# The last two token tiles of the second batch are projected beside the first attention instead of before it

## The edit

Six of the eight tiles (`OPENED = 6`) go through the opening. Tiles 6 and 7, the last two of the second batch, are projected in steps 0 and 3 of the first attention, and their keys and queries are transposed in steps 3 and 6, in the three banks that the second batch's maxima use. Those maxima now go tile by tile in rising order, from tile 0 with its 128 keys to tile 3 with its 512, two heads at a time by a table of steps, where before a pair of wide tiles' heads came with each step, and a pair of tile 0's with every third. The small buffer of the rotation moves out of the arena, whose place the attention uses.

```diff
--- before.py
+++ after.py
@@ -46,30 +46,38 @@
 
 
 
+
 MAX_BANKS = 3
-TURN_AT = ((9, 3), (17, 2), (25, 1), (26, 0))
-MAX_STEPS = 27
+OPENED = 6
+PROJECT_AT = {6: 0, 7: 3}
+TURNED_STEP = {6: 3, 7: 6}
+AGAIN_AT = {0: 5, 1: 10, 2: 18, 3: 25}
+MAX_PAIRS = ((0, 0), (0, 0), (1, 0), (1, 0), (2, 0), (2, 0), (3, 0), (4, 1), (4, 1), (5, 0), (5, 1), (6, 1),
+             (7, 1), (8, 1), (9, 1), (9, 1), (10, 2), (11, 2), (12, 2), (13, 2), (14, 2), (14, 2), (15, 2), (15, 2), (16, 3), (16, 3),
+             (17, 3), (18, 3), (19, 3), (20, 3), (21, 3), (23, 3))
+MAX_STEPS = 26
 
 
 def max_beside_ops():
 
-    ops, narrow = [], 0
+    ops, done = [], {}
     for step in range(MAX_STEPS):
-        free = 2 - 2 * (step % 2)
-        if step < STEPS:
-            tile, n = TB - 1 - step // 8, step % 8
-            ops += [(step, "max", tile, 4 * (n // 2) + free + a) for a in range(2)]
-            if step % 3 == 2:
-                ops += [(step, "max", 0, 2 * narrow + a) for a in range(2)]
-                narrow += 1
-        ops += [(step, "turn", tile, None) for at, tile in TURN_AT if at == step]
+        ops += [(step, kind, c, None) for c in range(OPENED, NT) if PROJECT_AT[c] == step for kind in ("qk", "v")]
+        ops += [(step, kind, c, None) for c in range(OPENED, NT) if TURNED_STEP[c] == step for kind in ("keys", "queries")]
+        for at, tile in MAX_PAIRS:
+            if at == step:
+                free = 2 - 2 * (step % 2)
+                n = done[tile, free] = done.get((tile, free), -1) + 1
+                ops += [(step, "max", tile, 4 * n + free + a) for a in range(2)]
+        ops += [(step, "again", tile, None) for tile in range(TB) if AGAIN_AT[tile] == step]
     return ops
 
 
 BESIDE = max_beside_ops()
+FIRST_HEAD = {tile: min(k for k, op in enumerate(BESIDE) if op[1:3] == ("max", tile)) for tile in range(TB)}
 LAST_HEAD = {tile: max(k for k, op in enumerate(BESIDE) if op[1:3] == ("max", tile)) for tile in range(TB)}
 MAX_NO = [sum(op[1] == "max" for op in BESIDE[:k]) for k in range(len(BESIDE))]
-TURN_NO = [sum(op[1] == "turn" for op in BESIDE[:k]) for k in range(len(BESIDE))]
+AGAIN_NO = [sum(op[1] == "again" for op in BESIDE[:k]) for k in range(len(BESIDE))]
 
 OUT0, LN1, ADD1, NORM2, TURN1, INNER, EXPS, GATED, UP = 0, 6, 7, 11, 13, 17, 19, 22, 27
 LN3, ADD3, NORM4, TURN2, PREP = 28, 30, 33, 39, 41
@@ -162,9 +170,8 @@
     yield "parts", 1
     between = (((0, "turn", 1), (2, "parts", 2), (3, "qk", 3), (4, "v", 3)),
                ((0, "turn", 2), (1, "again", 0), (1, "parts", 3), (2, "qk", 4), (3, "v", 4), (5, "parts", 4), (6, "qk", 5)),
-               ((0, "v", 5), (0, "turn", 3), (1, "again", 1), (1, "parts", 5), (3, "turn", 4), (3, "qk", 6), (4, "v", 6),
-                (5, "parts", 6), (6, "turn", 5), (7, "qk", 7)),
-               ((0, "v", 7), (1, "again", 2), (1, "parts", 7), (2, "turn", 6), (4, "turn", 7)))
+               ((0, "v", 5), (0, "turn", 3), (1, "again", 1), (1, "parts", 5), (3, "turn", 4)),
+               ((0, "turn", 5), (1, "again", 2)))
     for i in range(TB):
         for pair in range(HEADS0 // 2):
             yield "pair", HEADS0 // 2 * i + pair
@@ -209,7 +216,7 @@
         QT = at("QT", base, [P, B, 8, S], f32r)
         KTr = at("KTr", base + 4 * 8192, [P, B, 8, S], f32r)
         PR = at("PR", base + 8 * 8192, [P, PSLOTS, 4, S], f32)
-        RT = arena[:, 4 * 4096:4 * 4096 + D]
+        RT = RB[:, 0:D]
 
         MASKQ = XN[:, TB:TB + 2, :].rearrange("p t c -> p (t c)")
         MSK = [XN[:, 2 * r:2 * r + 2, :].rearrange("p t c -> p (t c)") for r in range(2)]
@@ -638,9 +645,16 @@
                       allow_small_or_imprecise_dtypes=True)
             pool.iota(next_slot[:, :], [[1, 1]], base=1, channel_multiplier=P,
                       allow_small_or_imprecise_dtypes=True).then_inc(s_pool, 1)
-            for c in range(NT):
+            for c in range(OPENED):
                 pool.wait_ge(s_hi, c + 1)
                 low_parts(pool, *parts0(c))
+
+            def low_beside(step):
+
+                for c in range(OPENED, NT):
+                    if PROJECT_AT[c] + 2 == step:
+                        pool.wait_ge(s_hi, c + 1)
+                        low_parts(pool, *parts0(c))
 
             def keep_past(l, b, step):
 
@@ -665,6 +679,8 @@
 
             def attend(l, b, step):
 
+                if (l, b) == (0, 0):
+                    low_beside(step)
                 if step < STEPS:
                     keep_past(l, b, step)
 
@@ -757,6 +773,16 @@
                 nk = (i + 1) * P
                 pe.matmul(o[:, 0:nk], QT[row:row + 32, b, g, i * P:(i + 1) * P], KTr[row:row + 32, b, g, 0:nk],
                           start=True, stop=True).then_inc(s_mps, 1)
+
+            def turn_part(c, n, o):
+
+
+                b, i = divmod(c, TB)
+                pe.wait_ge(s_pad, c + 1)
+                src = QP0[:, b, i, :] if n else KP0[:, c % 2, :]
+                for g in range(4):
+                    mm = pe.transpose(o[:, g * P:(g + 1) * P], src[:, g * P:(g + 1) * P], ident[:, :])
+                mm.then_inc(s_tps, 1)
 
             def turn_again(b, i, o, no):
 
@@ -804,6 +830,8 @@
             def attend(l, b, step):
 
                 if step == 0 and l == 0 and b == 1:
+                    pe.wait_ge(s_tev, 2 * NT)
+                    pe.wait_ge(s_ve0, NT)
                     pe.wait_ge(s_rq, 2 * TB)
                 if step == 0 and l == 1:
                     pe.wait_ge(s_tev, 2 * NT + 2 * TB * (b + 1))
@@ -820,14 +848,30 @@
 
                 for k, kind, tile, head in max_ops(step):
                     if k >= MAX_BANKS:
-                        if BESIDE[k - MAX_BANKS][1] == "max":
+
+                        had, n = BESIDE[k - MAX_BANKS][1:3]
+                        if had == "max":
                             pe.wait_ge(s_mrd, len(MUNITS) + MAX_NO[k - MAX_BANKS] + 1)
+                        elif had == "again":
+                            pe.wait_ge(s_rq, TB + AGAIN_NO[k - MAX_BANKS] + 1)
+                        elif had == "qk":
+                            pe.wait_ge(s_qkve, n + 1)
+                        elif had == "v":
+                            pe.wait_ge(s_ve0, n + 1)
                         else:
-                            pe.wait_ge(s_rq, TB + TURN_NO[k - MAX_BANKS] + 1)
+                            pe.wait_ge(s_tev, 2 * n + (2 if had == "queries" else 1))
                     if kind == "max":
+                        if k == FIRST_HEAD[tile]:
+                            pe.wait_ge(s_tev, 2 * (TB + tile) + 2)
                         maxima(1, tile, head, max_bank(k))
+                    elif kind == "again":
+                        turn_again(1, tile, max_bank(k), AGAIN_NO[k])
+                    elif kind == "qk":
+                        project_qk(tile // TB, tile % TB, max_bank(k))
+                    elif kind == "v":
+                        project_v(tile // TB, tile % TB, max_bank(k))
                     else:
-                        turn_again(1, tile, max_bank(k), TURN_NO[k])
+                        turn_part(tile, 1 if kind == "queries" else 0, max_bank(k))
 
             def after0(b, step):
 
@@ -1004,6 +1048,8 @@
                     turned = n
                 if kind == "again":
                     pe.wait_ge(s_tev, 2 * turned + 1)
+                    if again:
+                        pe.wait_ge(s_rq, again)
                     turn_again(0, n, bank(6), n)
                     again = n + 1
                 if kind == "pair":
@@ -1018,9 +1064,9 @@
                         pe.wait_ge(s_mrd, 2 * (n - 1))
                     for m in (2 * n, 2 * n + 1):
                         maxima(0, *MUNITS[m], bank(m % 4))
-            pe.wait_ge(s_tev, 2 * NT)
-            pe.wait_ge(s_qkve, NT)
-            pe.wait_ge(s_ve0, NT)
+            pe.wait_ge(s_tev, 2 * OPENED)
+            pe.wait_ge(s_qkve, OPENED)
+            pe.wait_ge(s_ve0, OPENED)
             pe.wait_ge(s_const, 2)
             pe.wait_ge(s_w0, 64)
             pe.wait_ge(s_ld, 64)
@@ -1195,9 +1241,18 @@
                     did(sc.activation(NA, NA, ACT.Exp, scale=-1.0), s_na)
 
             def max_beside(step):
+                for c in range(OPENED, NT):
+                    if PROJECT_AT[c] + 1 == step:
+                        sc.wait_ge(s_ro, c + 1)
+                        sc.wait_ge(s_tps, 2 * (c - 1))
+                        high_parts(sc, did, settle, *parts0(c))
                 for k, kind, tile, head in max_ops(step):
-                    if kind == "turn":
-                        store_again(1, tile, max_bank(k), TURN_NO[k])
+                    if kind == "again":
+                        store_again(1, tile, max_bank(k), AGAIN_NO[k])
+                    if kind == "keys":
+                        store_padded(tile // TB, tile % TB, 2 * tile + 1, *tunits(0)[0], max_bank(k))
+                    if kind == "queries":
+                        store_padded(tile // TB, tile % TB, 2 * tile + 2, *tunits(0)[1], max_bank(k))
 
```

(12 more changed lines are left out.)

## The computation

```python
x = x + _layernorm(_L0_attn_ref(_layernorm(x), ...))
x = x + _layernorm(_L0_ffn_ref(_layernorm(x), ...))     # 8 experts, top 2
x = x + _layernorm(_L1_attn_ref(_layernorm(x), ...))    # differential attention
x = x + _layernorm(_L1_ffn_ref(_layernorm(x), ...))     # 64 experts, top 4, and 2 shared

def _L0_attn_ref(x, rms_w, wq, bq, wk, bk, wv, bv, wo, bo):
    residual = x
    xn = rms_norm(x, rms_w)
    q = apply_rope((xn @ wq + bq).reshape(B, S, NUM_HEADS, HEAD_DIM))
    k = apply_rope((xn @ wk + bk).reshape(B, S, NUM_HEADS, HEAD_DIM))
    v = (xn @ wv + bv).reshape(B, S, NUM_HEADS, HEAD_DIM)
    scores = jnp.einsum('bshd,bthd->bhst', q, k) / sqrt(HEAD_DIM)
    scores = jnp.where(causal, scores, -jnp.inf)
    probs = jax.nn.softmax(scores, axis=-1)
    out = jnp.einsum('bhst,bthd->bshd', probs, v).reshape(B, S, KEY_DIM)
    return out @ wo + bo + residual
```

## Where the time went without the edit

| what | value |
|---|---|
| median of 3 runs | 551.67 us (544.67 to 553.88) |
| the profiled execution's own time | 544.21 us |
| its span | 542.4 us |
| mean granted TensorE clock | 0.856 |

### Profiler output for the unedited kernel

The page is one execution under the profiler, slowest core; times in us unless marked ns, Lnnn a source line. Parts: engine busy times, 40 slices in busy tenths (PEclk is TensorE's granted clock), DMA queues, the critical chain, the costliest instruction groups (busy, mean ns, idle before and its releaser), DMA issues.

```text
span 542.4 us, 9045 instructions
## 1 busy us (share of the span) xinstructions
PE 426.7 (79%) x2742; PEld 282.4 (52%) x2742; DVE 321.8 (59%) x1049; ACT 258.0 (48%) x543; POOL 183.1 (34%) x297
## 2 busy tenths in 40 slices
PE   1878849989876686488779768897968999999970
PEld 1544424444533454454335534454537999999860
DVE  5768967554254647634324542616798666666758
ACT  2322334443476126456454665423175777777404
POOL 6111102221233203223121342200017777778870
PEclk9989955555988799879789897788887999999995
DMA  7791100000000000000000201049924666666632
GB/s 240 244 349 48 49 11 1 2 1 1 0 1 2 0 19 2 0 2 1 0 0 1 91 28 39 1 155 385 365 65 125 190 191 191 188 190 187 181 101 95
DMA packets 37754, 50.72 MB, mean 94 GB/s; under 512 B 3664, under 2 KB 29264, under 8 KB 37712
## 3 DMA queue, kind: packets, MB, share of 16 engines
q1 hardware_dynamic: 33104, 37.60, 20.6%
q0 software_dynamic: 4608, 12.59, 8.8%
HBM read 31.30 MB, written 18.87 MB: 93 GB/s over the span
## 4 chain that ended last, share of the span: by engine, by line
PE 63%; DVE 21%; ACT 7%; issue 7%; DMA 1%; POOL 0%; SPq 0%; DVEq 0%; POOLq 0%
PE PSUM L786 11%; PE PSUM L1110 11%; PE PSUM L1097 5%; PE PSUM L730 5%; PE PSUM L800 4%; PE PSUM L758 3%; PE PSUM L1088 3%; PE PSUM L924 3%; PE PSUM L951 3%; PE PSUM L736 2%; DVE st L1412 2%; PE PSUM L943 2%; PE PSUM L723 2%; PE PSUM L859 2%; ACT PR L1178 2%
## 5 line engine op out<-in xcount | busy, mean ns | idle before, releaser
L1178 ACT ACTIVATE PR<-PSUM 128x1024 f32<-128x1024 f32 (+1 forms) x96 | 81.5, 880 | 61.9 <-PE PSUM L800 61.6
L653 POOL TENSOR_SCALAR_AFFINE_SELECT PR<-PR 128x256 f32<-128x256 f32 x128 | 51.5, 418 | 163.6 <-ACT PR L1178 162.5
L1507 DVE CUSTOM_DVE_ANT_0 XN<-PSUM,XN 128x128 f32<-128x128 f32 (+3 forms) x128 | 56.0, 488 | 26.4 <-PE PSUM L758 26.0
L1110 PEld LDWEIGHTS PSUM<-QP,XT 128*128 128x128 f32 x512 | 68.6, 195 | 3.4 <-issue 0.2
L1110 PE MATMUL PSUM<-QP,XT 128*128 128x128 f32 x512 | 69.0, 279 | 0.0
L786 PE MATMUL PSUM<-PR,VA 128*32 128x256 f32 (+3 forms) x512 | 60.6, 569 | 8.8 <-DVE XT L1557 8.8
L800 PE MATMUL PSUM<-QT,KTr 32*128 32x384 f32 (+7 forms) x256 | 45.3, 431 | 13.6 <-ACT PR L1178 11.0
L758 PE MATMUL PSUM<-KTr,QT 32*128 32x128 f32 (+3 forms) x128 | 40.3, 531 | 12.1 <-DVE mx L1507 10.9
L800 PEld LDWEIGHTS PSUM<-QT,KTr 32*128 32x128 f32 (+1 forms) x256 | 24.2, 223 | 45.9 <-issue 26.1
L520 POOL TENSOR_TENSOR QP<-QK,QP 128x128 f32<-128x128 f32 (+1 forms) x16 | 9.8, 611 | 104.3 <-ACT KP L508 53.2
L686 POOL DMA_INDIRECT QP<-tokens,tok_of x24 | 23.9, 996 | 58.6 <-DVE tok_of L1828 51.6
(11 more groups left out here) (260 smaller groups left out, 785.6 us busy)
## 6 DMA issues: line engine op xcount, KB each, us to landing
expert_outputs<-PR SPq DMA_DIRECT2D x1, 8192.0 KB, 27.7
arena<-in_wgu SPq DMA_DIRECT2D x4, 2048.0 KB, 15.7
expert_outputs<-QP SPq DMA_DIRECT2D x64, 128.0 KB
arena<-in_wd SPq DMA_DIRECT2D x2, 2048.0 KB, 18.1
wq_sb<-in_wqkv SPq DMA_DIRECT2D x2, 768.0 KB, 5.3
X<-in_x SPq DMA_DIRECT2D x2, 512.0 KB, 4.3
QP<-in_wsgu SPq DMA_DIRECT2D x1, 1024.0 KB, 6.1
tokens<-XN SPq DMA_DIRECT2D x2, 512.0 KB, 6.7
```

The source lines that it names most:

```text
L653: ins = pool.affine_select(diag, diag, [[0, 2], [1, P]], ALU.is_ge, 0.0, base=0, channel_multiplier=-1)
L1110: mm = pe.matmul(bank(2 + 2 * part + r % 2)[:, 0:P], WB[:, r, w0:w0 + P], XGT[:, r, kt * P:(kt + 1) * P], start=(kt == 0), stop=(kt == KT ...
L1178: did(sc.activation(PR[:, n % PSLOTS, 2 * half:2 * half + 2, 0:WIDTH[chunk]], PSUM[:, 2 * half:2 * half + 2, 0:WIDTH[chunk]], ACT.Exp, sca ...
L1507: did(dv.tensor_tensor_reduce(MSK[m % 2][:, 0:nk], o[:, 0:nk], MASKQ[:, S - nk:S], op0=ALU.add, op1=ALU.max, scale=1.0, scalar=NEG, accum_ ...
```

## A guess before measuring

The prediction took VectorE to bound the opening towards its end and TensorE the first attention, at half clock. Gains of 5 us and 10 us, 15 less a little for ScalarE's copies, took 551.7 to about 537 us, between 525 and 555.

## On the chip

Change in run time: +2.0%.

The median went from 549.41 us to 558.97 us (10 runs each, on the same chip), a ratio of 1.0205 with an interval of 1.0165 to 1.0244. The forecast was 537 us, between 525 and 555. The changed kernel's times lie close together (557.5 to 560.9 us), those of the kernel before spread over 544.2 to 553.9 us. The profiled execution of the changed kernel took 558.31 us; that of the kernel before, 544.21 us, was one of its fastest, so the two traces lie 14 us apart where the medians lie 10 apart. A profile of a long execution of the kernel before is among the experiments. The ratios given with the experiments leave out executions of a slower state, with a lower granted clock, so a ratio can stand above 1 beside a lower median.

The account below looks back on a forecast made before the run.

Parts of the forecast that it names:

- this step of the forecast: First attention: 45 us with the moved work in it, in place of 55 us, so 10 us gained.
- Two tiles leave the opening, 5 us less: Opening: about 4.4 us of VectorE work leave the path, taken as 5 us with the waits for transposes.
- Dense stretches of projections raise the clock, and it stays full from then on: First attention, first and fourth steps: projection stretches of some 6 us at half clock bring full clock from then on.
- The rival of the forecast: First attention: pauses behind projections drop the clock; up to 17 us paid for 5 gained, about 563 us; slower by over 2%: 0.12.
- At full clock the attention's old 55 us become 28, and all of it with the moved work and some imperfect overlap 45: First attention: TensorE's 55 us become about 28, about 37 with the added 8.6; VectorE about 35; imperfect overlap gives 45.
- Part of the gain may be lost where later stages' clock shifts: Stages after the first attention: a shifted clock may cost part of the gain; no size given.

## Review

### Why the prediction was wrong

The main cause: the moved projections were put where TensorE sets the pace, at half clock, so the first attention became longer, 62.4 us in place of 55.0 in two profiles of the kernel before (51.1 in a third), where the forecast had it 10 us shorter. So this step of the forecast missed by 17 us, more than any other. The first of the attention's four groups of heads, which holds both tiles' projections, grew from 10.97 to 24.50 us. The two query and key projections (3.67 and 3.33 us), the two value projections (1.03 each) and one tile's transposes (0.60 and 0.66) are 10.3 us of that, and TensorE's new waits for VectorE's bias and values 3.0 us. With only TensorE's projections done a second time in the kernel before, and nothing else moved, that group grew by 11.75 us, the whole first attention by 8.2 us, and the kernel took 562.45 us instead of 549.4. With only the new order of the maxima it took 546.99 us, as before within its interval.

This alone does not make up the whole difference. The kernel took 9.6 us longer by the medians; opening and first attention together took 138.0 us, against 134.7, 139.7 and 131.6 us in three profiles of the kernel before: 3.3 us more, 1.6 less and 6.4 more. The second cause comes on top: the second batch's attention and what follows it up to the second block's, instructions that the change does not touch, ran at a granted clock of 0.75 and took 102.8 us, where the first two of those profiles show 92.4 us (0.89) and 99.1 us (0.79). With 24 transposes for nothing in that attention, which brought the clock back to 0.86, 7.6 of the 9.6 us were gone.

Point by point:

- Two tiles leave the opening, 5 us less: this held. The opening took 75.6 us, against 79.7 in one profile of the kernel before and 84.6 in another, and VectorE's busy time in it fell by 4.5 us (60.1 to 55.6), although TensorE's clock there was lower than in the first of them (0.85 against 0.91).
- Dense stretches of projections raise the clock, and it stays full from then on: the first half held, the second failed, and this is the step on which the forecast broke. The clock rose at 79.7 us, as the 3.67 us of projection were over and had been paid at half clock; it fell at 83.1 us, after TensorE had waited 0.53 and 1.27 us for VectorE to empty the banks. The same happened at the second projection. Over the first group the granted clock was 0.71, over the last group 0.51. The projections were themselves slow until the clock rose, and the wait behind them, for the engine that takes their result, gave the clock away again. The clock did come back later, 0.99 over the second group and 0.77 over the third, and groups two to four together took 6.1 us less than before, less than half of what the first had added. The rival of the forecast named this mechanism, slow projections and waits behind them that drop the clock. That its time, 563 us, lies near the measured 559 is in part luck: it put up to 17 us on the attention, which grew by 7.4 us, and nothing on the stage behind it.
- At full clock the attention's old 55 us become 28, and all of it with the moved work and some imperfect overlap 45: mis-sized. The second group ran at 0.99 of the clock and took 10.3 us, against 13.5 us at 0.50: a quarter less, not a half (the two are not quite the same work: the maxima in it are narrower now, and 1.3 us of a moved tile's transposes are in it). In it TensorE waited 1.3 us for VectorE (0.6 for maxima, 0.7 for the queries that carry them) and 0.3 us for a ScalarE copy. As a rough estimate from that row, four such groups would be 41 us and the moved work at full clock another 8.6, about 50 us, so a clock that stayed full would have gained about 5 us here, not 10.
- A full clock at the attention's start would not have saved the change: with transposes for nothing in the opening's waits the clock was full there and the first projection took 1.98 us, the first group still 22.6 us, and the kernel 556.6 us. Behind that projection came the wait of 1.27 us for VectorE, and the second projection was slow again, 3.39 us.
- Part of the gain may be lost where later stages' clock shifts: named in passing and left out of the sum, and it was worth 3.7 to 10.4 us, by which profile of the kernel before one takes. That it is the clock is shown by adding work: 24 transposes for nothing in the first four steps of the second batch's attention made the changed kernel faster, 551.4 instead of 559.0 us, with that stage at 96.4 us and 0.86. The same transposes in the kernel before changed nothing (ratio 1.003, 0.998 to 1.008). Why the clock falls there in the changed kernel, whose ten times all lie at 557.5 us or more, while the kernel before keeps it in some executions, stays open: in the changed kernel's trace it fell 3 us behind that attention's first scores, at a wait of 0.81 us for VectorE. Nor is the loss always as large: with the transposes put into the opening instead, the changed kernel's stage took 99.4 us at 0.79.

The Trainium skill, "TensorE: Matmul & The Clock Gate", section "What's actually happening", says that the throttled state is the default, released by activity, and that the monitor's windows do not start with the kernel, so that the moment of a change varies between runs. The traces are in keeping with this: the kernel before had its first attention at 0.51 in two executions and the stage behind it at 0.89 in one and 0.79 in the other. The same page of the Trainium skill, section "HAM oscillation — how this bites in real kernels", describes matmul bursts with waits for DMA between them that drop the clock each time, so that each burst starts slow. The second projection resembles this, 3.33 us against 1.98 at full clock, though the waits before it were for VectorE and only 0.53 and 1.27 us long.

### What to carry to other kernels

Before work is moved beside a stage, ask which engine bounds that stage and at which clock the row says it runs: here, work moved from a place where VectorE sets the pace to one where TensorE does cost its full length, and nearly twice that length because TensorE was at half clock there (3.67 and 3.33 us for projections of 1.98). Don't book a rise of the clock as a gain unless what follows the dense stretch keeps TensorE busy; here a burst, followed by a wait for the engine that empties its banks, paid the slow clock and lost the fast one. And where a kernel's times spread, compare several executions' stages before a difference of one trace is put down to the change.

### What the runs showed of the hardware

TensorE can be busy for 91% of 55 us and stay almost throughout at 1.2 GHz: in the first profile of the kernel before, the first attention, made mostly of matmuls with 32 rows or 32 columns of the array, was granted 0.50 to 0.53 in each of its groups. Whether the size of the matmuls is the reason was not tried, and their size alone does not fix the clock: in another execution the same attention had 0.59 and took 51.1 us. Work for nothing can make a kernel faster: 24 full transposes (128x128) gave back 7.6 us. And one program's time can spread by 12 us, 2%, with the granted clock, in stages whose VectorE and ScalarE work is the same to 0.2 us (544.2 us with stages of 79.7 and 92.4 us, 556.2 us with 84.6 and 99.1).
